# 130 unused TensorE products ahead of the expert loops of two routed stages

**Trace summary.** One profiled execution on the slowest core, in us unless ns is written; L12 is line 12 of the kernel. 1 busy time (PEld: TensorE's weight loads), 2 busy tenths in 40 slices (PEclk: granted clock), 3 DMA queues, 4 the chain that ended last, 5 costly groups with the idle time before them and its releaser, 6 DMA issues. The chain is left out here.

```text
span 2471.1 us, 31148 instructions
## 1 busy us (share of the span) xinstructions
PE 2043.6 (83%) x9906; PEld 1478.3 (60%) x9906; DVE 1445.3 (58%) x2422; ACT 1034.1 (42%) x2293; POOL 1185.2 (48%) x947
## 2 busy tenths in 40 slices
PE   7794639957899999999978779699978999917996
PEld 5583337735556556556544558556655777716995
DVE  5588114444999999999996655611344156541222
ACT  3213113316888888888873443321211034311220
POOL 1300655532898998998995630050234055333221
PEclk9695669957999999999998569699886889857997
DMA  7003123250111111111110000310230000051112
GB/s 286 12 1 86 68 76 112 83 150 35 50 38 53 52 35 53 52 35 53 53 52 1 27 12 1 92 51 1 71 98 14 1 1 1 16 177 53 39 39 84
DMA packets 74251, 136.64 MB, mean 55 GB/s; under 512 B 13729, under 2 KB 61040, under 8 KB 69165
## 3 DMA queue, kind: packets, MB, share of 16 engines
q1 hardware_dynamic: 60014, 109.12, 14.8%
q0 software_dynamic: 14080, 25.53, 3.1%
HBM read 91.37 MB, written 46.28 MB: 56 GB/s over the span
## 5 line engine op out<-in xcount | busy, mean ns | idle before, releaser
L2013 POOL TENSOR_TENSOR mamba_seen<-mamba_state,mamba_c_all 128x774 f32<-128x774 f32 x256 | 440.8, 1740 | 85.7 <-DVE mamba_state L2310 81.8
L2310 DVE TENSOR_TENSOR_SCAN mamba_state<-mamba_decay,mamba_inject_ps 128x774 f32<-128x774 f32 x256 | 450.0, 1758 | 2.8 <-ACT mamba_decay L2219 2.8
L2093 PE MATMUL mamba_y_ps<-mamba_seen,bimamba_ident 128*128 128x387 f32 x1024 | 376.9, 490 | 1.7 <-POOL mamba_seen L2013 1.5
L2219 ACT ACTIVATE mamba_decay<-mamba_dt,mamba_A 128x256 f32<-128x256 f32 x768 | 329.6, 499 | 10.6 <-DVE mamba_state L2310 9.0
L2296 DVE TENSOR_TENSOR mamba_inject_ps<-mamba_dtu,mamba_b_ps 128x774 f32<-128x774 f32 x256 | 248.1, 969 | 23.5 <-PE mamba_b_ps L2079 14.3
L2093 PEld LDWEIGHTS mamba_y_ps<-mamba_seen,bimamba_ident 128*128 128x128 f32 x1024 | 176.8, 192 | 86.9 <-POOL mamba_seen L2013 4.2
L3173 POOL TENSOR_TENSOR collab_keys<-collab_k_all,collab_mixing 108x1548 f32<-108x1548 f32 (+1 forms) x32 | 89.8, 2827 | 138.4 <-POOLq L67 78.8
L1553 POOL DMA_INDIRECT geluexp_z<-geluexp_mlp_sent_rows,geluexp_mlp_rows x40 | 53.3, 1334 | 151.4 <-DVE geluexp_mlp_sent_rows L1650 147.0
L2079 PE MATMUL mamba_b_ps<-mamba_parts,bimamba_sel 128*128 128x258 bf16 x256 | 72.0, 281 | 60.8 <-DVE mamba_inject_ps L2296 57.3
L1578 PE MATMUL geluexp_mlp_hid_ps<-geluexp_mlp_xt,geluexp_mlp_held 96*128 96x128 f32 x960 | 116.2, 278 | 0.0
L1324 POOL DMA_INDIRECT grouped_z<-grouped_mlp_sent_rows,grouped_mlp_rows x80 | 78.0, 974 | 77.8 <-DVE grouped_mlp_sent_rows L1450 58.7
(11 more groups left out here) (755 smaller groups left out, 4695.7 us busy)
## 6 DMA issues: line engine op xcount, KB each, us to landing
mamba_c_all<-mamba_c SPq DMA_DIRECT2D x32, 1032.0 KB, 5.5
grouped_xs<-embed_empty SPq DMA_DIRECT2D x1, 7760.0 KB, 28.0
grouped_mlp_rows<-grouped_xs SPq DMA_DIRECT2D x20, 388.0 KB
grouped_x_tok<-grouped_z SPq DMA_DIRECT2D x16, 384.0 KB, 6.5
geluexp_up<-in_geluexp_up SPq DMA_DIRECT2D x1, 4608.0 KB, 27.9
geluexp_down<-in_geluexp_down SPq DMA_DIRECT2D x1, 4608.0 KB, 38.1
shared_xs<-embed_empty SPq DMA_DIRECT2D x1, 3880.0 KB, 34.0
geluexp_xs<-embed_empty SPq DMA_DIRECT2D x1, 3880.0 KB, 40.3
```

Of the source, the lines that this page charges most:

```text
L2013: pool.tensor_tensor(seen[:, s % SEEN_BUFS].rearrange("p (c n) -> p c n", c=IC), state[:, s % STATE_BUFS].rearrange("p (c n) -> p c n", c=IC),
L2093: mm = pe.matmul(y_ps[:, i, 0:PART], ident[:], seen[:, s % SEEN_BUFS, i * PART:(i + 1) * PART], start=False, stop=(n == STATES - 1))
L2219: ins = act.activation(decay[:, buf, c, :, a:b], by_item(dt[:, t % 2])[:, c, :, a:b], ACT.Exp, scale=A[:, back(t), c, n:n + 1])
L2310: dve.tensor_tensor_scan(flat[0], flat[1], flat[2], 0.0, ALU.mult, ALU.add).then_inc(sem["scanned"], 1)
```

**Starting point.**

| what | value |
|---|---|
| time, median of 3 runs | 2469.21 us (2458.74 to 2470.41) |
| the profiled execution: its own time | 2472.82 us |
| its span | 2471.1 us |
| TensorE busy | 2043.6 us (83%) |
| mean granted TensorE clock | 0.86 |
| first product of the expert loop, grouped and gelu | at 344.55 us and 2241.87 us |

**Reference program.**

```python
# grouped: 16 experts of 128 hidden units, 4 experts per token, plus one dense unit
up = jax.nn.silu(jnp.einsum('td,edh->teh', xt, Wu) + bu)
gt = jnp.einsum('td,edh->teh', xt, Wg) + bg
act = up * gt * w_full[:, :, None]
y = jnp.einsum('teh,ehd->td', act, Wd) + w_full @ bd
sh = jax.nn.silu(xt @ sWu + sbu) * (xt @ sWg + sbg)
y = y + sh @ sWd + sbd
...
# gelu: 8 experts of 768 hidden units, 2 experts per token
def mlp(w1e, w2e):
    return jax.nn.gelu(toks @ w1e) @ w2e
```

**Change tried.** Both expert functions get a zeroed tile `spare`, set by VectorE at the head of its program, and an argument `idle_products`. TensorE waits for the tile and then makes that many products of 128x128 by 128x512 (bf16) into a PSUM bank that the loop later starts afresh; nobody reads them. It is 130 in the grouped stage and in the gelu stage and 0 in the shared stage.

```diff
 def expert_blocks(nc, h, name, E, k, W, HID, pieces, act_fn, ones_row, up, down, weights, x_tok, home, xs, z, ident,
-                  scattered, scatter, y):
+                  scattered, scatter, y, idle_products=0):
...
+        spare = st.sb("spare", [128, 512], BF16)
+        spare_ready = st.sem("spare_ready")
...
+                pe.wait_ge(spare_ready, 1)
+                for _ in range(idle_products):
+                    pe.matmul(hid_ps[:, 0, 0, :], spare[:, 0:128], spare[:], start=True, stop=True)
                 pe.wait_ge(loaded, count)
                 if ones_row:
                     pe.wait_ge(one_ready, 1)
...
             @block.vector
             def _(dve):
+                dve.memset(spare[:], 0.0).then_inc(spare_ready, 1)
                 for b in range(NB + 2):
...
-def ungated_blocks(nc, h, name, E, k, HID, act_fn, up, down, weights, x_tok, home, xs, z, ident, scattered, scatter):
+def ungated_blocks(nc, h, name, E, k, HID, act_fn, up, down, weights, x_tok, home, xs, z, ident, scattered, scatter, idle_products):
...
+                pe.wait_ge(spare_ready, 1)
+                for _ in range(idle_products):
+                    pe.matmul(hid_ps[:, 0, 0, :], spare[:, 0:128], spare[:], start=True, stop=True)
                 pe.wait_ge(loaded, count)
                 turn_x(0)
                 turn_x(1)
...
         expert_blocks(nc, h, "grouped", E, K, 2 * HID, HID, (1, HID), ACT.Silu, True, up, down, weights, r["x_tok"],
-                      r["home"], xs, z, r["ident"], r["scattered"], None, y)
+                      r["home"], xs, z, r["ident"], r["scattered"], None, y, 130)
...
         expert_blocks(nc, h, "shared", E, K, 2 * HID, HID, (2, HALF), ACT.Silu, False, up, down, weights, r["x_tok"],
-                      r["home"], xs, z, r["ident"], r["scattered"], None, y)
+                      r["home"], xs, z, r["ident"], r["scattered"], None, y, 0)
...
         ungated_blocks(nc, h, "geluexp", E, K, HID, ACT.Gelu_apprx_tanh, up, down, weights, r["x_tok"], r["home"], xs, z,
-                       r["ident"], r["scattered"], lambda pool: scatter_rows(pool, "geluexp", r["x_tok"], r["pos"], xs, K, r["scattered"]))
+                       r["ident"], r["scattered"], lambda pool: scatter_rows(pool, "geluexp", r["x_tok"], r["pos"], xs, K, r["scattered"]),
+                       130)
```

**Effect.** New time over old: 1.0044, so close to no change.

The changed kernel takes 2481.34 us (median) against 2468.81 us for the kernel before, measured beside it: a ratio of 1.0044, 95% interval 1.0028 to 1.006. The ratio is that of the two means; by it the change costs 11 us, 7 to 15 us by the interval (the two medians lie 12.5 us apart). The profiled execution took 2484.13 us, with a span of 2482.4 us against 2471.1 us. TensorE is busy for 57 us more (2100.6 us instead of 2043.6 us), about twice the length of one stream of products, and its mean clock is higher (0.871 instead of 0.86). Neither helps.

The account below looks back on a forecast made before the run. The prediction took the kernel to be bound by the scatters where the change acts; 13 us late less 2 us of warm start in the grouped stage, nothing in the gelu stage, gave 2469 + 11 = 2480 us, range 2471 to 2487.

Parts of the forecast that it names:

- the overhang: Grouped stage: stream ends near 357.6, 13 us behind the rows, and the expert loop starts that much late.
- The window is 18 us, not 48 us: Grouped stage: of 48.31 us TensorE idle, only 18 are free, from the barrier at 326.5 to the rows at 344.55.
- The price of the stream: 130 products: 12 at half clock in 5 us, 118 at about 217 ns in 25.6 us, 30.6 us in all.
- The row behind the price: Profile row of twelve 344-column bf16 products in 1.91 us, read as about 146 ns each, hence 217 ns for 512 columns.
- The warm start of the grouped loop: Grouped loop starts at full clock: first group 1.13 us instead of 2.07, some 2 us back over the first blocks.
- Nothing in the gelu stage: Gelu stream ends near 2224, some 18 us ahead of the rows; clock falls within about 4 us, so nothing won or lost.
- The rival: Products fit the grouped window, both loops start warm: 2 and 3.5 us back, 2464 us; chance 0.06 for over 0.5% faster.

**Why the prediction was right.**

The main cause of the 11 us is the overhang of the stream in the grouped stage: the 130 products start behind a barrier that TensorE passes 18 us before the rows arrive, take 29.8 us, and so keep TensorE from rows that are already there for 12.7 us; a start at the full clock gives 2.1 us back.

- **The window is 18 us, not 48 us.** The prediction said that TensorE's idle 48.31 us before the grouped loop are mostly time before a barrier at which it waits for GpSimd to issue scatters, so that products placed in the loop's block cannot begin before 326.5. Right: TensorE was at that barrier from 296.4 and GpSimd reached it at 326.4; the stream began at 327.47, and with the same 130 products moved ahead of that barrier, behind the dense unit's last product, the kernel took as long as before (ratio 1.0, 0.9988 to 1.0013), while the loop again waited for its rows.
- **The price of the stream.** Predicted were 217 ns per product at the full clock, read off narrower products by their width, 5 us at half clock at the start, 30.6 us in all, an end near 357.6. Measured: 213 ns, 3.9 us at half clock (327.47 to about 331.4), 29.8 us, an end at 357.25; the first product came 0.97 us behind the barrier instead of 0.5 us. For the 5 us and the 0.5 us the prediction gave no row. The stream was 0.8 us shorter than forecast and began 0.5 us later, and these misses cancel in part, so that an end within 0.4 us of the forecast is in part luck. The Trainium skill (TensorE: Matmul & The Clock Gate, Back-to-back issue gap) gives N / 2.4 + 2.5 ns for an isolated product of N columns at the full clock, which is 216 ns here; the trace agrees within 2%. For a sustained stream of pairs of weight load and product the same section of the Trainium skill gives about 131 ns at 512 columns; this stream is one (62 products and 61 loads in 13.2 us), and the trace does not agree: it ran at 213 ns.
- **The row behind the price.** Twelve products of 344 columns in 1.91 us are 159 ns each by division, not the 146 ns that the prediction put down. The 146 ns are the right pace all the same: the products behind them start 1.75 us after the first of the twelve (1432.67), in a line of the kernel before that the prediction did not show; the 1.91 us run on to the modelled end of the last product.

```profile
1434.42 1.33 PE L2554 MATMUL quant_up_ps<-quant_xq,quant_w1q 96*128 96x344 bf16 x8
```

- **All of the overhang is lost, and only the overhang.** With 200 products in the grouped stage and none in the gelu stage the grouped loop's fourth first-layer group came 25.1 us later than before, against 10.6 us in the changed kernel and 9.9 us with 130 in the grouped stage alone (that kernel was 8 us slower, ratio 1.0031, 1.0019 to 1.0043), and the kernel was 28 us slower (ratio 1.0112). With 60 products there and none in the gelu stage, ending 2.8 us ahead of the rows, the loop started 18.1 us behind the barrier, as without any. So the products have no cost of their own that these runs can see; one of under some 3 us could hide in the intervals of the whole times.
- **The warm start of the grouped loop.** Predicted 2 us; from the first transposition to the fourth first-layer group it is 8.4 us in the kernel before and 6.35 us after the change, 2.1 us.
- **Nothing in the gelu stage.** The prediction said that the stream ends some 18 us before the rows and that the clock has fallen again by then. It ended 18.8 us before them, and the clock was at 0.50 for the last 14 us of the wait. With the products in the gelu stage alone the kernel took as long as before (ratio 0.9999, 0.9986 to 1.0013). The first 24 products of that loop took 4.9 us instead of 5.3 us, but 4.4 to 5.3 us in the four other traces without any products there, so that difference is not the stream's.
- **The rival.** The way to a faster kernel was that both streams fit and both loops start warm, for 2 and 3.5 us. It was refuted for 130 and 130. With 67 and 212 products, both ending just ahead of their rows, the kernel was 5 us faster (ratio 0.998, 0.9968 to 0.9992): the mechanism is there, the counts missed it on both sides, too many in one stage and too few in the other. The prices of this rival were too high: the traces show 2.0 to 3.0 us in the gelu stage instead of 3.5, a figure for which the prediction gave no row, and with 67 products 0.8 us in the grouped stage instead of 2, because the clock fell within the loop's first group.

What stays open: the way from the grouped loop's fourth first-layer group to the first product of the gelu loop, in which no kernel was changed, took between 1884.0 and 1895.9 us in the eight traces (1888.9 before, 1890.4 after the change). The whole time of a single trace therefore says little here, and the verdicts rest on the means of many runs and on lateness counted within a stage. The 10.6 us read in the grouped stage and the 11 us of the whole agree within the interval, but a few microseconds more or less in other stages could not be seen.

**What to carry to other kernels.**

Before filling an engine's idle time, look for the barriers inside it: idle time that ends in a wait for data can begin as a wait for another engine, and work put behind the barrier has only the rest (here 18 of 48 us). Filler that keeps a clock up must end only just ahead of the awaited data: here a gap of 0.28 us gave a warm loop, one of 1.26 us a clock that fell in the loop's first group, and one of 2.8 us a cold start. So its count has to be set for each stage from that stage's window and the measured price of one piece; every piece too many is lost in full, and a stream that ends far too early wins nothing.

**What the runs showed of the hardware that was not expected.**

The clock did not always stay up equally long behind the last product. Behind the gelu stream of the changed kernel it stayed up 4.2 us (end 2235.2, 0.86 between 2238 and 2240, so a fall at 2239.4), and behind the 130 products ahead of the barrier 4.5 us, but behind the 60 products in the grouped stage only 2.2 us.

In the run with 67 the clock held over an idle gap of 1.26 us and then fell all the same, while TensorE did the sparse first transpositions and the first group of the loop: the fall came at 346.0 (0.51 between 346 and 347), 4.1 us behind the stream's last product, about as late as behind the gelu stream with nothing in between. So a gap of a microsecond does not make sure of a warm start. The gelu loop of the same run, whose 24 products follow each other without a gap, stayed at the full clock; but its gap was only 0.28 us, so whether the shorter gap or the denser work kept its clock up is not shown.

The rise was quicker behind the dense streams of products, 2.6 to 4.1 us after their first product (3.9 us in the grouped stage of the changed kernel), than in loops that start cold, 4.9 to 7.1 us after their first transposition (7.1 us in the gelu loop before the change). These loops begin with two short transpositions and waits between them.
